# A two-layer cross-attention model on one core: front rebuilt, keys rotated per tile

### What is the reference?

```python
h = _layernorm(x)                                        # 4 x 256 x 256
x = x + tanh(g_xattn[0]) * softmax(h @ ctx.T / 16, mask) @ ctx
h = _layernorm(x)                                        # layer 0 feed-forward, ternary weights
act_quant = lambda x: clip(round(x * s), -128, 127) / s  # s = 127 / max|x| of the row
weight_quant = lambda w: clip(round(w * s), -1, 1) / s   # s = 1 / mean|w|
f = silu(act_quant(h) @ weight_quant(w1).T) * (act_quant(h) @ weight_quant(w3).T)   # hidden 704
x = x + tanh(g_ffn[0]) * (act_quant(f) @ weight_quant(w2).T)
h = _layernorm(x)                                        # layer 1: 16 heads, 4 key heads of 128
q, k, v = rms_norm(h @ wq), rms_norm(h @ wk), h @ wv     # q and k are then rotated by cos, sin
k, v = concat(rms_norm(ctx @ wk_ctx), k), concat(ctx @ wv_ctx, v)
x = x + tanh(g_xattn[1]) * (softmax(q @ k.T / sqrt(128) + causal) @ v) @ wo
x = x + tanh(g_ffn[1]) * mixture_of_experts(_layernorm(x))   # 32 experts, 6 a row, and a shared one
```

### What was edited?

- Layer norms run in groups of rows (six and two, then four and four, then two and six), each with its own power on GpSimd.
- The rounding multiply-adds of the weights, rows and hidden rows go from VectorE to ScalarE; the subtraction of the constant for the hidden rows goes to GpSimd.
- `wq` and `wo` are loaded straight into the place of their low parts, and split in eight pieces: the high part on ScalarE, the low part on GpSimd.
- The weights of the feed-forward are loaded before `ctx_sb`; the scores wait for `ctxT` alone, and the softmax stands ahead of the weights' sums on VectorE.
- The hidden products lie in one row of 1,408 values in PSUM, so that silu and the product take one instruction each. The down product comes one tile later.
- Batch 0's context keys and values are computed before the feed-forward's first product, its own norms, keys and values during the last tiles.
- In the loop and the prologue, the rotation of the keys comes before their norm, and goes tile by tile.

```diff
@@ loads
-            sp.dma_start(ctxT[...], ...).then_inc(s_ctx, 16)
-            sp.dma_start(ctx_sb[...], ...).then_inc(s_ctx, 16)
+            sp.dma_start(ctxT[...], ...).then_inc(s_ctxT, 16)
...
+            sp.dma_start(ctx_sb[...], ...).then_inc(s_ctx, 16)
...
-            for n in range(4):          # stag, four pieces, each after the split of the one before
+            sp.dma_start(wq_raw[:, :, :], wq.rearrange("(k p) n -> p k n", p=P)).then_inc(s_wq, 16)
+            sp.dma_start(wo_raw[:, :, :], wo.rearrange("(h p) n -> p h n", p=P)).then_inc(s_wo, 16)
@@ GpSimd
+            for t in range(T):
+                whole_hidden(t)         # hq = hid - MAGIC
+                if t == 3:
+                    norm_power(0, 2, 5)
+                if t < 4:
+                    split_chunk(t)      # lo = raw - hi
+                elif t == 4:
+                    pool.wait_ge(k_ssq, 2)
+                    chain(key_scales(0, 2))
...
+                else:
+                    split_chunk(t - 2)
+            for n in (6, 7):
+                split_chunk(n)
+            norm_power(2, 8, 6)
@@ ScalarE
+            for i, w in enumerate((w1f, w3f, w2f)):
+                nc.scalar.activation(w[:, :, :], w[:, :, :], ACT.Identity, bias=magic[:, 0:1], scale=wscale[:, i:i + 1]).then_inc(w_round, 1)
+            high_chunk(0)
+            key_raw(0, 0)
+            key_raw(1, 1)
+            high_chunk(1)
+            for half in range(2):
+                act.wait_ge(qs_ready, half + 1)
+                for t in range(4 * half, 4 * half + 4):
+                    nc.scalar.activation(XN[:, t, :], XN[:, t, :], ACT.Identity, bias=magic[:, 0:1], scale=qs[:, t:t + 1]).then_inc(x_round, 1)
+                value_high(half, 2 + half)
+            high_chunk(2)
...
-                nc.scalar.activation(sil[:, s, 0:BANK], ...)
-                nc.scalar.activation(sil[:, s, BANK:HID], ...).then_inc(sil_done, 1)
-                if t >= 1:
-                    move_hqT(t - 1)
+                nc.scalar.activation(sil[:, s, :], psf[:, at:at + HID], ACT.Silu, scale=dq1[:, t:t + 1]).then_inc(sil_done, 1)
+                if t >= 2:
+                    move_hqT(t - 2)
...
+                act.wait_ge(hs_ready, t + 1)
+                nc.scalar.activation(hid[:, s, :], hid[:, s, :], ACT.Identity, bias=magic[:, 0:1], scale=hs[:, t:t + 1]).then_inc(hid_round, 1)
+                if t < 5:
+                    high_chunk(t + 3)
+                if t in (1, 2):
+                    key_square(t - 1)
@@ TensorE
-            for t in range(T):
-                turn_hidden(t)
+            for t in range(T + 1):
                 if t + 2 < T:
                     up(t + 2)
-                down(t)
-            pe.wait_ge(x2_done, T)
-            transposes(2 * T, XN)
+                if t:
+                    if t == 6:
+                        turn_rows(2 * T, 0, 6)
+                    turn_hidden(t - 1)
+                    if t == 7:
+                        pe.wait_ge(hid_done, 7)
+                        first_key(2, lnB, 0, 0)
+                        first_key(3, lnB, 0, 1)
+                    if t == 8:
+                        first_key(2, lnB, 2, 2)
+                        pe.wait_ge(hid_done, 8)
+                        first_key(3, lnB, 2, 3)
+                    down(t - 1)
@@ VectorE, rounding
-            for t in range(T):
-                last = nc.vector.tensor_scalar(big[:, t, :], XN[:, t, :], qs[:, t:t + 1], MAGIC, ALU.mult, ALU.add)
@@ VectorE, hidden(t)
-                chain(nc.vector.tensor_scalar(hid[:, s, :], hid[:, s, :], hs[:, t:t + 1], MAGIC, ALU.mult, ALU.add))
-                nc.vector.tensor_scalar(hq[:, s, :], hid[:, s, :], MAGIC, None, ALU.subtract).then_inc(hq_done, 1)
@@ VectorE, prologue
+                    if j == UB - 3 and not old:
+                        norm_key(2)
+                        norm_key(3)
+                        v.wait_ge(rstd_ready, 6)
+                        normalise_rows(2, 8)
@@ VectorE, loop
-                    if j == UB - 3 and old and new:
-                        norm_keys()              # both tiles; rope_keys() at UB - 2
+                    if j == UB - 4 and old and new:
+                        turn_half(2)
+                    if j == UB - 3 and old and new:
+                        add_turned(2)
+                        turn_half(3)
...
+                    if j == UB - 4 and old and new:
+                        by_cos(2)
+                    if j == UB - 3 and old and new:
+                        norm_key(2)
+                        by_cos(3)
```

More of the change, by code:

```diff
@@ L73, in build @@
         place(0)
+        wq_at = nc.sbuf_base
         wq_p = pair("wq", [P, KD, NH * DH])
         place(192)
+        wo_at = nc.sbuf_base
         wo_p = pair("wo", [P, NH, D])
+        wq_raw = over("wq_raw", [P, KD, NH * DH], wq_at + 16384)
+        wo_raw = over("wo_raw", [P, NH, D], wo_at + 16384)
         place(0)
@@ L199, in build, with row, over_next @@
             pen = kt2_flat[:, 3 * T * (E + 2):3 * T * (E + 2) + T * NGRP].rearrange("p (t g) -> p t g", t=T)
+        def row(at):
+            spot = [at]
+            def over_next(name, shape, dt=F32, size=4):
+                a = over(name, shape, spot[0], dt)
+                n = size
+                for d in shape[1:]:
+                    n *= d
+                spot[0] += -(-n // 32) * 32
+                return a
+            return over_next
+        ctxT = over("ctxT", [P, B, KD, M], bat_at)
+        ctx_sb = over("ctx_sb", [P, B, 2, D], kst_at)
+        lay = row(kst_at + 8192)
+        w1f, w3f = [lay(name, [P, KD, HID]) for name in ("w1f", "w3f")]
+        XN = lay("XN", [P, T, D])
+        lay = row(v_at)
+        pT = lay("pT", [P, 2, T * P])
+        madd = lay("madd", [P, B * M])
+        cs = lay("cs", [P, 2, 2, DH])
+        ones = lay("ones", [P, P])
+        gate_sb = lay("gate_sb", [P, KD, E])
+        mrow = lay("mrow", [P, B * M], U8, 1)
+        big = over("big", [P, T, D], q_at)
+        w2f = over("w2f", [P, HC, D], qt_at)
+        lay = row(pa_at)
+        w1q, w3q = [lay(name, [P, KD, HID], BF16, 2) for name in ("w1q", "w3q")]
+        w2q = lay("w2q", [P, HC, D], BF16, 2)
+        xqT = lay("xqT", [P, KD, T * P], BF16, 2)
+        hq = lay("hq", [P, 2, HID], BF16, 2)
+        hqT = lay("hqT", [P, 2, HC, P], BF16, 2)
+        sil = lay("sil", [P, 2, HID])
+        xq = over("xq", [P, T, D], pa_at + 2 * 2816 + 3072 + 4096 + 2816 + 3072, BF16)
+        hid = lay("hid", [P, 2, HID])
+        wsum, wmean, wnorm, wscale = [lay(name, [P, 3]) for name in ("wsum", "wmean", "wnorm", "wscale")]
+        tgw = lay("tgw", [P, 1])
+        magic = lay("magic", [P, 1])
+        valid = lay("valid", [P, B])
+        mx, nb, sm, co, amax, qs, dq1, dq3, ha, hs, hc = [
+            lay(name, [P, T]) for name in ("mx", "nb", "sm", "co", "amax", "qs", "dq1", "dq3", "ha", "hs", "hc")]
         ps = es.enter_context(nc.psum_tensor("ps", [P, 8, 512], F32))
+        psf = ps[:, :, :].rearrange("p a n -> p (a n)")
         s_x = [sem(f"x_loaded{b}") for b in range(B)]
         s_ctx = sem("ctx_loaded")
+        s_ctxT = sem("ctxT_loaded")
+        s_wq = sem("wq_loaded")
+        s_gate = sem("gate_weights_loaded")
+        s_wo = sem("wo_loaded")
         s_msk = sem("mask_loaded")
@@ L456, in _ @@
             last.then_inc(consts_made, 1)
[L458 to L471, removed]
@@ L472, in _, with whole_hidden @@
-            ln_power(2)
+            pool.wait_ge(s_gate, 16)
+            chain(nc.gpsimd.tensor_scalar(gate_p[0][:, :, :], gate_sb[:, :, :], 1.0, 1.0, ALU.mult, ALU.mult))
+            nc.gpsimd.tensor_tensor(gate_p[1][:, :, :], gate_sb[:, :, :], gate_p[0][:, :, :].bitcast(F32), ALU.subtract).then_inc(gate_split, 1)
+            norm_power(0, 4, 3)
+            norm_power(4, 8, 4)
+            def whole_hidden(t):
+                s = t % 2
+                pool.wait_ge(hid_round, t + 1)
+                if t >= 2:
+                    pool.wait_ge(hqT_done, t - 1)
+                nc.gpsimd.tensor_scalar(hq[:, s, :], hid[:, s, :], MAGIC, 1.0, ALU.subtract, ALU.mult).then_inc(hq_done, 1)
@@ L708, in attention @@
                         nc.scalar.activation(qsq[:, :], qraw[:, :], ACT.Square).then_inc(q_sq, 1)
+                    if j == UB - 3 and not old:
+                        for n in range(1, B):
+                            move_lnT(B + 1 + n, n, n - 1)
                     if j == 1 and old and new:
@@ L790, in mm3, with turn_rows, first_key @@
                 return mm(out, lhs[1], rhs[0], start=False, stop=stop)
-            def transposes(n, XN):
-                for b in range(B):
-                    for i in range(2):
-                        t = 2 * b + i
-                        pe.wait_ge(ln_done, n + t + 1)
-                        for k in range(KD):
-                            last = tr(ps[:, b, k * L + i * P:k * L + i * P + P], XN[:, t, k * P:(k + 1) * P], identf[:, :])
```

(189 more changed lines are left out.)

337 lines of the change are left out of this document (157 added, 180 removed).

### What does the profiler show before the change?

One profiled execution on the slowest core, in us unless ns is written; L12 is line 12 of the kernel. 1 busy time (PEld: TensorE's weight loads), 2 busy tenths in 40 slices (PEclk: granted clock), 3 DMA queues, 4 the chain that ended last, 5 costly groups with the idle time before them and its releaser, 6 DMA issues.

```text
span 868.5 us, 12007 instructions
## 1 busy us (share of the span) xinstructions
PE 743.7 (86%) x3761; PEld 584.0 (67%) x3764; DVE 605.3 (70%) x1128; ACT 415.8 (48%) x817; POOL 311.1 (36%) x356
## 2 busy tenths in 40 slices
PE   2704647379999999899998999989999999999997
PEld 2502333367776778667776687767888888888886
DVE  4896962666696676966779688777666666666665
ACT  1203324257665667557675566544434434434332
POOL 3054201655595565945579366630000000000000
PEclk9865868699999999999999999999999999999999
DMA  7413000000000000000000100012433233343321
GB/s 261 156 48 97 2 0 24 1 0 2 0 1 1 13 0 0 0 12 0 0 0 0 37 1 1 6 36 75 140 128 118 94 127 115 97 127 111 100 91 49
DMA packets 25117, 44.90 MB, mean 52 GB/s; under 512 B 2752, under 2 KB 9728, under 8 KB 24832
## 3 DMA queue, kind: packets, MB, share of 16 engines
q1 hardware_dynamic: 23552, 43.98, 15.6%
q10 hardware_dynamic: 1536, 0.56, 0.2%
HBM read 43.35 MB, written 1.18 MB: 51 GB/s over the span
## 4 chain that ended last, share of the span: by engine, by line
PE 66%; DVE 21%; issue 5%; ACT 4%; DMA 2%; SPq 1%; POOL 1%; DVEq 0%; ACTq 0%
PE ps L788 13%; PE ps L790 13%; PE ps L789 13%; PE ps L940 4%; PE ps L942 3%; PE ps L941 3%; PE ps L1002 3%; PE ps L1014 3%; DVE nmx L1410 3%; PE ps L1072 3%; DVE paT_lo L1320 2%; PE ps L1048 2%; DMA w2f<-in_w2T 1%; DVE qf L1487 1%; DVE XN L1202 1%
## 5 line engine op out<-in xcount | busy, mean ns | idle before, releaser
L788 PE MATMUL ps<-lnT_hi,W_hi 128*128 128x512 f32 x272 | 106.0, 390 | 0.0
L790 PE MATMUL ps<-lnT_hi,W_lo 128*128 128x512 f32 x272 | 105.8, 389 | 0.0
L789 PE MATMUL ps<-lnT_lo,W_hi 128*128 128x512 f32 x272 | 105.8, 389 | 0.0
L524 POOL TENSOR_TENSOR pa<-pa,rin 128x384 f32<-128x384 f32 (+1 forms) x64 | 62.6, 978 | 119.3 <-DVE rin L1428 119.2
L732 ACT ACTIVATE aT_hi<-aT 128x512 fp32r<-128x512 f32 x68 | 43.0, 632 | 109.3 <-DVE aT L1353 109.3
L619 ACT ACTIVATE paT_hi<-ps 128x512 fp32r<-128x512 f32 x112 | 62.8, 597 | 67.7 <-PE ps L1072 67.5
L625 ACT ACTIVATE pa<-ps,nbq,qsc 128x384 f32<-128x384 f32 (+1 forms) x128 | 91.9, 730 | 5.3 <-DVE nbq L1417 5.3
L1320 DVE TENSOR_TENSOR paT_lo<-ps,paT_hi 128x512 fp32r<-128x512 f32 x112 | 73.3, 679 | 17.1 <-ACT paT_hi L619 17.0
L1320 DVE TENSOR_TENSOR aT_lo<-aT,aT_hi 128x512 fp32r<-128x512 f32 x68 | 47.1, 693 | 47.2 <-ACT aT_hi L732 47.2
L1596 DVE TENSOR_TENSOR hT<-hT,cb 128x512 f32<-128x512 f32 x64 | 44.2, 691 | 41.1 <-ACT hT L726 38.2
L1410 DVE TENSOR_REDUCE nmx<-ps 128x2 f32<-128x768 f32 (+1 forms) x64 | 69.2, 1082 | 1.9 <-PE ps L1063 1.9
(11 more groups left out here) (239 smaller groups left out, 1864.3 us busy)
## 6 DMA issues: line engine op xcount, KB each, us to landing
cb<-c_rows SPq DMA_DIRECT2D x64, 256.0 KB, 3.5
kst<-in_experts SPq DMA_DIRECT2D x34, 384.0 KB, 3.0
stag<-in_wq SPq DMA_DIRECT2D x2, 1024.0 KB, 8.4
stag<-in_wo SPq DMA_DIRECT2D x2, 1024.0 KB, 5.5
X<-in_x SPq DMA_DIRECT2D x4, 256.0 KB, 4.8
ctxT<-in_ctxT_in SPq DMA_DIRECT2D x1, 1024.0 KB, 12.5
ctx_sb<-in_ctx_in SPq DMA_DIRECT2D x1, 1024.0 KB, 15.4
ctB<-in_ctxT_in SPq DMA_DIRECT2D x4, 256.0 KB, 2.5
```

What stands on the lines that cost most here:

```text
L524: nc.gpsimd.tensor_tensor(pa[:, s, i, 0:n], pa[:, s, i, 0:n], rin[:, s, i:i + 1].to_broadcast([P, n]), ALU.mult).then_inc(pn_done, 1)
L788: mm(out, lhs[0], rhs[0], start=start, stop=False)
L789: mm(out, lhs[0], rhs[1], start=False, stop=False)
L790: return mm(out, lhs[1], rhs[0], start=False, stop=stop)
```

### How long did it take before?

| What | Value |
|---|---|
| median of three runs | 872.11 us (869.91 to 873.2) |
| the profiled execution | 870.35 us, span 868.5 us |
| TensorE matmul busy | 743.7 us (86%) |
| VectorE busy | 605.3 us (70%) |
| ScalarE busy | 415.8 us (48%) |
| GpSimd busy | 311.1 us (36%) |
| chain that ended last | PE 66%, DVE 21%, issue 5%, ACT 4%, DMA 2% |

### Did it help?

The kernel now needs 5.2% less time.

The changed kernel takes 827.01 us (median of four runs, 824.71 to 828.42) against 872.22 us before (four runs as well): a ratio of 0.9484, with a 95% interval of 0.9457 to 0.951, or 45.2 us less. The profiled execution has a span of 822.9 us against 868.5 us.

A forecast was written before the change was run, and what follows sets the result against it. In the first 185 us no engine is full and the chain of waits sets the time; behind it TensorE stays nearly full, its arithmetic unchanged. 872.11 - 21 + 3 - 26 - 4 = 824 us, range 807 to 842 us.

The forecast's parts named there:

- The sign: Whole kernel: faster, given a chance of 0.96; within half a per cent 0.02, slower 0.02.
- the two large terms of the sum: Minus 21 us up to the feed-forward's first product, and minus 26 us between its last sum and the first query.
- two other terms: Plus 3 us in the feed-forward, and minus 4 us from the first query to its low part.
- a part that was said to change little: Attention loop: rotating keys per tile should change little, since TensorE sets the pace; no term in the sum.
- Up to the first product: Front, until the feed-forward's first product: it starts near 53 us in place of 73.67, minus 21 us.
- two reasons: Before the first product: softmax starts about 11 us earlier; later splits and scaling on ScalarE give 10 us more.
- the second reason: Before the first product: rows slowed beside GpSimd's splits; splits come later, scaling goes to ScalarE, 10 us gained.
- The feed-forward: First product to last sum: VectorE relieved, ScalarE, GpSimd and TensorE get more work; 51 us, plus 3.
- From the last sum to the first query: Norms, transposes, a load, keys and values move into the feed-forward; about 2 us remain, minus 26 us.
- From the first query to its low part: A 15.0 us stretch: half the key norms are ready, six rows must still be normalised; minus 4 us.
- The loop: Attention loop: rotating the keys per tile should change little, since TensorE sets the pace; no size given.
- The strongest way to a slower kernel: Feed-forward: strict order of silu, maximum, rounding and cast takes 12.8 us a tile, not 6.0; kernel 875 us.

### Why the prediction held, and which of its steps failed

The forecast was 824 us, in a range of 807 to 842, and the kernel takes 827.0. The sign holds, and so do the two large terms of the sum, 21 and 26 us less. That the total came within 3 us is partly luck: two other terms missed by 7 and 5 us, and a part that was said to change little gave 5 us back.

**The main cause: the chain of the front is shorter.** The work that stood between the feed-forward's last sum and the first query (norm, transposes, a load, key and value products) now lies beside and ahead of the feed-forward, 28.6 us less. The stretch up to the feed-forward's first product lost its wait for weights and its rows held by GpSimd, 22.4 us less. The feed-forward gives 9.8 us of that back. The span falls by 45.6 us, and 40.7 of them are there once the low part of the first query is done, at 124.1 us in place of 164.8.

**Up to the first product: right in its sum, not in its parts.** Forecast 21 us less, measured 22.4. The forecast had two reasons. The first was worth 11 us in it: the softmax no longer stands behind the weights. Its first exponential does start 13.6 us earlier, at 19.3 us in place of 32.9, but the weights' sums now stand behind the softmax's maxima and still ahead of the first sum into X. With the load and the order of this stretch alone put back, the first product comes 7.6 us later and the kernel loses 7.6 us. So about 15 us are left for the second reason, worth 10 in the forecast, and for all else that changed there; the term came out because its two parts missed in opposite directions.

The second reason, that the norm's and the rounding's rows were slow while GpSimd split weights, was shown in the kernel before: with its splits held until the rows were rounded, 16.6 us of such rows became 4.8 us and the first product came 13.0 us earlier. The forecast put each of these rows at over 1 us, which is only their mean: of the eight normalised ones two took 1.98 and 4.66 us, beside GpSimd instructions of 1.93 and 4.50 us, and the others about 0.4. 5.0 of the 13.0 us were left at the end of the feed-forward, and the kernel was 3 to 4 us faster: the collision moved with the splits. In the changed kernel the eight normalised rows take 2.6 us. It moves the splits into the feed-forward too; there their high parts and the rounding of the hidden rows are ScalarE's. What moving the rounding to ScalarE gave in this first stretch was not tried alone.

**The feed-forward: the size failed.** It was to take 51 us, 3 more than before, and took 57.9: the work that the change adds to it was put far too low. The product of hidden rows of the last tile starts 41.9 us after the first product, as against 40.1 before; VectorE in the kernel before, then in the changed one:

```profile
113.81 1.06 DVE L1277 SCALAR_TENSOR_TENSOR pT<-ps,dq,pr 128x512 f32<-128x512 f32 x2
```

```profile
93.09 0.89 DVE L1435 TENSOR_TENSOR hid<-ps,sil 128x704 f32<-128x704 f32 x1 [2.40 <-ACT sil L687]
```

Behind that the tail is 16.0 us against 7.9: TensorE does the key products (5.99 us) and the value products (3.63 us) of batch 0's own rows ahead of the last two down products, and the last tile's cast, on GpSimd, stands behind a split. With those four products put behind the feed-forward the tail was 11.3 us, and that cast held it. So, by the tails, about 4.7 of the 9.8 us are these products, 3.4 the rest of the tail, and 1.7 the tiles before. In that run the tiles before the tail took 1.2 us more, so the whole feed-forward was only 3.5 us shorter. Putting only the last two casts back on VectorE did not change when TensorE could start that tail.

**From the last sum to the first query: right.** Norm, transposes, a load, key and value products stood there in a chain of 28.0 us, and were to leave 2. Forecast 26 us less, measured 28.6. With all eight products, and the context's squares, norm and second load, put behind the feed-forward, the stretch was 15.0 us: 15.6 of the 28.6 us are the products out of it, and the other 13.0 the norm, the transposes and the load off the chain. The kernel lost 12.6 us by that, and 4.4 us with the four products of batch 0's own rows alone put behind. That is what moving them into the feed-forward and ahead of it earns, net of what they cost there. The norm, the transposes and the load were not put back alone.

**From the first query to its low part: failed.** It was to be 4 us shorter, and was 0.5 us longer. The forecast counted the work that is taken away from VectorE and the six rows that are still normalised there, and not GpSimd. GpSimd in the order of time in the changed kernel, then VectorE, then TensorE:

```profile
101.16 6.98 POOL L495 TENSOR_TENSOR wo_lo<-wo_raw,wo_hi 128x1024 fp32r<-128x1024 f32 x3
111.22 1.46 POOL L465 TENSOR_TENSOR rstd<-ve,minus_half 128x6 f32<-128x6 f32 x1 [3.08 <-DVE ve L1313]
...
113.93 1.70 POOL L502 TENSOR_TENSOR krs<-kve,minus_half 128x8 f32<-128x8 f32 x1
115.59 1.26 POOL L522 TENSOR_TENSOR qf<-qraw,CW 128x512 f32<-128x512 f32 x1
```

```profile
116.10 2.44 DVE L1638 TENSOR_TENSOR kst<-kst,krs 128x512 f32<-128x512 f32 x2
118.45 2.42 DVE L1317 TENSOR_SCALAR XN<-X,mv,rstd 128x256 f32<-128x256 f32 x6
```

```profile
119.41 2.79 PE L890 MATMUL ps<-identf,XN 128*128 128x128 f32 x12 [9.21 <-DVE XN L1317]
```

ScalarE had the query ready at 110.8 us, but GpSimd first takes the norm's power, which waits for the last sum's variance, and then the keys' scales; it comes to the query at 115.6 us. VectorE needs these scales to multiply the keys, and the six rows stand behind that multiplication. So TensorE, which must transpose the six rows before it may turn the query, idles for 9.21 us. That this is the cause is read from the trace and the order of the program, not tried.

**The loop: failed.** The rotation of the keys per tile was to change little, since TensorE sets the pace there. TensorE does so on average, but at one place in each of three passes it waited about 2 us for the rotated keys, 6.1 us in all; the change makes that 2.9. With the old order put back in the loop alone the wait was 6.1 us again, the stretch from the attention's first to its last sum went from 382.6 to 388.0 us, and the kernel lost 6.1 us.

**The strongest way to a slower kernel** was that silu, maximum, rounding and cast of a tile in strict order would take 12.8 us a tile. The order is strict within a tile, but two tiles overlap: the first tile's cast runs from 59.2 to 61.8 us, and the next tile's silu starts at 60.0. A tile takes 4.3 to 5.9 us from one silu to the next, and up to the last tile's hidden product the feed-forward is only the 1.7 us longer that are told above.

In sum, 6.8 us too little for the feed-forward and 4.5 us for the stretch behind the first query stood against 4.9 us for all that follows (3.7 of them in the attention), 2.6 us for the stretch ahead of the first query and 1.4 us for the one up to the first product: 2.4 us in all, by the spans.

### What carries over to other kernels?

In a front that no engine fills, add up the chain stage by stage and ask of each piece of work moved into a neighbouring stage which engine pays for it there: eight products moved forward, with the squares and the norm that belong to them, earned 12.6 us, though four of them held up the last sums of the stage that took them in. An engine that is full on average can still wait at a fixed place in each pass of a loop; the view of who waits for a tile shows it, and here the order that let it wait cost 6.1 us in three passes. Before work goes to GpSimd, look at which VectorE instructions run beside it and how they read, since holding the splits back from one stage gave 13.0 us there and cost 8.0 us of it in the next.

### What did the runs show of the hardware?

A VectorE instruction beside GpSimd's splits can be held for about their length, and not every one is. VectorE in the changed kernel, beside GpSimd:

```profile
96.16 2.60 DVE L1471 TENSOR_TENSOR lnB_lo<-lnB,lnB_hi 128x512 fp32r<-128x512 f32 x1
...
106.90 0.69 DVE L1416 TENSOR_TENSOR V_lo<-ps,V_hi 128x512 fp32r<-128x512 f32 x1 [2.38 <-ACT V_hi L653]
```

The first has both inputs in SBUF; the same step took 0.69 us in the kernel before, with GpSimd idle. The second, of the same size, has one input in PSUM, ran in the midst of a split and was not held. The Trainium skill says so in "SBUF — State Buffer", section "Who interferes with whom": a VectorE instruction with two SBUF inputs contends with a GpSimd instruction that reads SBUF, one with at most one SBUF input outside the modes with two ports does not. The trace agrees, 2.60 against 0.69 us. One tile input alone did not keep an instruction free, though: two of the eight normalised rows of the kernel before, each with one tile in SBUF and two values a row, took 1.98 and 4.66 us beside GpSimd instructions of 1.93 and 4.50 us, and 0.41 us with GpSimd idle. In which mode they ran the trace does not show.

GpSimd's cast, a subtraction that writes bf16, was slow: 2.56 us for 704 values a row from float32, where VectorE had taken 0.53 us, and where GpSimd itself rounded 2,048 values a row to the matmul format in 1.90 us. Whether the type of the output makes it slow was not tried.

The granted clock moved the tail of the feed-forward: from 91 to 96.9 us, with TensorE busy 3.46 of 5.9 us, it was 0.53, near the lower of its two levels, and the key products right behind took 5.99 us; the value products, equally many, at 1.00, took 3.63 us. With the last two casts put back on VectorE, the clock of the same key products was 0.84, and they took 4.38 us (4.31 in the chain).
